# Attention, first 512 queries: a dummy product behind every row score of the first pairs

## What was changed

Seven dummy products of 512 columns a layer become thirteen: behind units 0 to 12 instead of behind 0, 2, ..., 12. Each is on partitions 0 to 47 and writes a bank that nothing reads at that time.

```diff
@@ -2766,7 +2766,7 @@
                     fill(x)
                     if pair == FIRST_PAIRS:
                         warm_halves(HALF, HALF // 2)
-                    elif x[1] % 2 == 0:
+                    else:
                         warm_half(0, PV_BANK, HALF)
             for x in tiles:
                 if x[0] == "turn":
```

## The program it belongs to

```python
B, L, _ = h.shape
qkv = (h @ Wqkv + bqkv).reshape(B, L, 3, H, HD)      # L = 1024, H = 16, HD = 16
q, k, v = jnp.moveaxis(qkv, 2, 0)
attn = jnp.einsum('blhd,bmhd->bhlm', q, k) * HD ** (-0.5)
attn = jax.nn.softmax(attn, axis=-1)
out = jnp.einsum('bhlm,bmhd->blhd', attn, v).reshape(B, L, D)
```

## Baseline

| what | value |
|---|---|
| time, median of 3 runs | 924.21 us (923.57 to 927.5) |
| the profiled execution: its time, and the span of its slowest core (core 2) | 928.51 us, 927.0 us |
| mean granted clock, cores 0 to 7 | 0.872 to 0.893 |
| PE, DVE, ACT busy over the span | 74%, 71%, 58% |
| granted clock, layer 1: 286 to 292.5 us, 292.5 to 300, 300 to 310, 310 to 315, 315 to 320 | 1.00, 0.84, 0.50, 0.88, 1.00 |
| granted clock, layer 2: 594 to 600 us, 600 to 606, 606 to 612, 612 to 618 | 1.00, 0.61, 0.53, 1.00 |
| L2749, the dummy products of both layers | 178, from 292.7 to 621.4 us |

### Its profile

One profiled execution on the slowest core, in us unless ns is written; L12 is line 12 of the kernel. 1 busy time (PEld: TensorE's weight loads), 2 busy tenths in 40 slices (PEclk: granted clock), 3 DMA queues, 4 the chain that ended last, 5 costly groups with the idle time before them and its releaser, 6 DMA issues. The chain is left out here.

```text
span 927.0 us, 16881 instructions; the slowest of 8 cores (918.3 to 927.0 us)
## 1 busy us (share of the span) xinstructions
PE 683.0 (74%) x5282; PEld 349.5 (38%) x5297; DVE 660.0 (71%) x1373; ACT 541.0 (58%) x687; POOL 257.6 (28%) x246
## 2 busy tenths in 40 slices
PE   1233573145769999999975796899999998565886
PEld 0112332122536433333333384643333334334474
DVE  3676757886685899999617557589999971887632
ACT  5867863126833388777871633337777787254422
POOL 1121336345744004000002643310350000354443
PEclk9997778557979799999996997989999999778897
DMA  8994000021035101000003103410100000021000
GB/s 263 333 316 172 0 1 1 0 89 60 1 99 114 36 2 36 2 2 2 1 2 78 70 2 109 107 43 2 36 2 2 2 2 2 30 118 42 0 1 12
DMA packets 18469, 50.78 MB, mean 55 GB/s; under 512 B 3904, under 2 KB 10957, under 8 KB 15950
## 3 DMA queue, kind: packets, MB, share of 16 engines
q1 hardware_dynamic: 18376, 49.70, 17.2%
q10 hardware_dynamic: 8, 0.00, 0.0%
HBM read 45.16 MB, written 4.47 MB: 54 GB/s over the span
## 5 line engine op out<-in xcount | busy, mean ns | idle before, releaser
L2865 ACT ACTIVATE arena<-ps 128x1024 f32<-128x1024 f32 x256 | 247.6, 1022 | 76.4 <-PE ps L2719 75.9
L2813 DVE TENSOR_REDUCE arena<-ps 128x1 f32<-128x512 f32 x448 | 276.2, 684 | 13.9 <-PE ps L2689 11.9
L2735 PE MATMUL ps<-arena 128*32 128x256 f32 x2048 | 158.6, 390 | 3.4 <-ACT arena L2865 1.5
L2689 PE MATMUL ps<-arena 48*128 48x512 bf16 x480 | 155.2, 392 | 1.9 <-DVE arena L2810 1.6
L2719 PE MATMUL ps<-arena 49*128 49x512 bf16 x512 | 114.7, 381 | 4.8 <-ACT arena L2865 4.1
L2689 PEld LDWEIGHTS ps<-arena 48*128 48x128 bf16 x480 | 41.6, 94 | 121.2 <-issue 117.0
L2018 POOL TENSOR_TENSOR arena<-arena,neghalf 128x4 f32<-128x4 f32 (+1 forms) x12 | 16.9, 1406 | 239.7 <-DVE arena L1984 130.7
L162 ACT ACT_TABLE_LOAD x15 | 19.2, 1283 | 98.0 <-PEq L2205 21.4
L2152 PE MATMUL ps<-arena,w 128*128 128x512 bf16 (+1 forms) x236 | 60.3, 418 | 17.0 <-DVE arena L2144 14.1
L2735 PEld LDWEIGHTS ps<-arena 128*32 128x32 f32 x2048 | 43.4, 108 | 69.6 <-issue 64.2
L2651 POOL COPY arena<-arena 128x64 f32<-128x64 f32 x64 | 11.6, 236 | 168.2 <-PE ps L2735 167.9
(11 more groups left out here) (389 smaller groups left out, 1226.9 us busy)
## 6 DMA issues: line engine op xcount, KB each, us to landing
arena<-in_ada_w SPq DMA_DIRECT2D x6, 1536.0 KB, 23.1
arena<-in_w SPq DMA_DIRECT2D x7, 1024.0 KB, 11.4
arena<-qk SPq DMA_DIRECT2D x72, 64.0 KB, 2.3
qk<-arena SPq DMA_DIRECT2D x16, 256.0 KB, 2.4
arena<-in_cond_w SPq DMA_DIRECT2D x1, 3584.0 KB, 12.7
arena<-in_w SPq DMA_DIRECT2D x3, 768.0 KB, 8.1
arena<-in_w SPq DMA_DIRECT2D x1, 2048.0 KB, 24.8
arena<-in_ada_w SPq DMA_DIRECT2D x1, 1792.0 KB, 9.7
```

What stands on the lines that cost most here:

```text
L2689: return nc.tensor.matmul(m.ps[:, bank:bank + BANK], q_st[rows, s, j // 2, q * P:(q + 1) * P], k_st[rows, s, j // 2, half * BANK:(half + 1 ...
L2735: mm = nc.tensor.matmul(m.ps[32 * j:32 * j + 32, PV_BANK + cols.start:PV_BANK + cols.stop], v_st[:, h // 2 % 2, t, j, :], prob[:, step % S ...
L2813: nc.vector.tensor_reduce(maxes[:, h % 2, col, half:half + 1], m.ps[:, bank:bank + BANK], AX.X, ALU.max).then_inc(maxed.sem, 1)
L2865: nc.scalar.activation(prob[:, step % SLOTS, 2 * r:2 * r + 2, :].rearrange("p j n -> p (j n)"), m.ps[:, (2 + 2 * r) * BANK:(4 + 2 * r) * B ...
```

## On the chip

About level: a run takes 0.22% less time than it did.

In 20 runs of each the changed kernel takes 922.54 us in the median, the kernel before 924.83 us; the ratio is 0.9978 (95% interval 0.9967 to 0.9988). Runs in which a whole die stood at a lower clock are left out of this ratio and of the experiments' ratios, and the experiments' times leave out everything of 928 us and more, where mostly two cores of a die stood at a lower clock.

The account below looks back on a forecast made before the run. DVE was taken to bound the stage at full clock, PE at half. Dummies cost +2 us if the clock falls (926.5 us), holding in both layers wins 7 (917 us); a partial hold, about -3, gives 921.5 us, range 915.5 to 927.5.

Parts of the forecast that it names:

- At full clock the added products are free.: Rounds of two units and a pair: with one added dummy, five products take 1.07 us, under DVE's 1.22 us.
- At half clock each costs 0.43 us.: Added dummies in slow rounds, two of layer 1's six and about three of layer 2's: +2 us in all.
- A held clock wins 3.5 to 4 us a layer.: First 16 maxima end about 2 us earlier, and the turn comes about 2 us sooner still.
- Seven us in all, from two layers.: Gain of 3.5 to 4 us a layer, 7 in all, on the path since units and key scores await the turn.
- Held in both layers: Case in which the clock holds in both attention layers: the kernel takes 917 us.
- The clock would hold in part of the layers and cores.: Added products close only part of the gaps, so the clock holds, or falls later, in part: about -3 us.
- The forecast of -3 us: Whole kernel: expected change from a clock holding or falling later in part of layers and cores; predicted time 921.5 us.

## Afterwards

### Why the prediction was right, and where it missed

The main cause of the outcome is TensorE's clock in layer 1's first pairs. Before, it fell to 0.50 there about 6 us behind the first pair and came back 13.7 us later (17.1 on one core), on 8 of 8 cores of the profiled execution. With the denser dummies it stayed at 1.00 on all 8, and the way from the first pair to the first key score went from 24.9 to 20.2 us. With the denser dummies in layer 1 alone the kernel took 921.8 us, beside 925.2 of the kernel before on the same chip; in layer 2 alone it took 924.2. These are medians of 7, 11 and 8 runs, and the intervals of both ratios hold 1; it is the traces that show the cause.

- *At full clock the added products are free.* Right. With the denser dummies in layer 2 alone, a core without any in layer 1 that kept its clock there needs 12.8 us to the turn and 7.4 behind it, exactly what the changed kernel needs. DVE's 1.22 us a round is the bound in both.
- *At half clock each costs 0.43 us.* Never seen: no core with the added products fell in any trace, 40 passes of layer 1 in five kernels (the change, the denser dummies in layer 1 alone, three added dummies in place of six, and the change with either of two delays behind layer 1's attention).
- *A held clock wins 3.5 to 4 us a layer.* Right in kind, small in size: 4.7 us. 1.6 came from earlier maxima, 1.8 from the shorter wait ahead of the turn (both in the sum), and another 1.3 behind the start of the turn, of which only the transposes' own 0.4 can be read off one row.
- *Seven us in all, from two layers.* This is the step that failed. The second layer's fall was read from the slowest core, and only that one core of eight had it; the middle core took 12.7 us to the turn there before and after. What the slowest core shows is a selection: the fall had added 3.1 us to its way to the turn. Held in both layers, the kernel was to take 917 us; the clock did hold in both, and it took 922.5.
- *The clock would hold in part of the layers and cores.* Missed: it held on all. The forecast of -3 us came out near the -2.3 measured by luck: too little hold was expected and too much gain in layer 2, two errors that cancel, and a loss that I had not priced took the rest.
- *The loss.* Between the attentions the middle core takes 116.9 us instead of 115.0. Work and order are the same there; the clock is not. The view of stretches, counted back alike from layer 2's first pair, core 3 before (115.0 us between the attentions) and core 5 after (118.1 us, over the middle core):

```profile
515.00:555.00 40.00, 37.32 (x271) 26.41 (x270) 23.72 (x50) 19.63 (x24) 26.82 (x20) 1.00 0.03 10
555.00:565.00 10.00, 4.28 (x23) 3.60 (x22) 6.62 (x22) 2.66 (x4) 4.40 (x5) 0.78 0.33 85
...
575.00:592.00 17.00, 15.52 (x121) 13.48 (x120) 9.91 (x18) 3.70 (x6) 0.00 (x0) 0.92 0.53 145
```

```profile
513.00:553.00 40.00, 36.91 (x264) 26.10 (x262) 22.31 (x49) 18.86 (x22) 24.26 (x18) 0.96 0.00 1
553.00:563.00 10.00, 4.59 (x18) 3.68 (x19) 6.68 (x23) 3.17 (x5) 4.96 (x5) 0.68 0.43 141
...
573.00:590.00 17.00, 15.53 (x116) 12.89 (x115) 8.96 (x17) 3.49 (x5) 0.00 (x0) 0.88 0.45 136
```

The granted clock is 0.96, 0.68 and 0.88 where it was 1.00, 0.78 and 0.92. The other cores bear this out. Over all traces without a delay, on the cores whose clock was at either 0.50 or 1.00 throughout, the stretch takes 117.5 us in the mean of the 17 cores that spend 34.1 us of it at half clock, 115.1 us on the 12 with 30.7 us, 114.2 us on the 8 with 27.3 us and 113.9 us on the one with 23.9 us. Before, 3 of 8 cores had the 34.1 us, after the change 5 of 8. So the loss goes with more time at half clock in this stretch. That holding the clock in layer 1 brings this about is less sure: the stretch takes 113.9 to 117.1 us, 115.1 in the mean, on the 12 cores whose clock fell ahead of it (the kernel before, and the denser dummies in layer 2 alone), and 112.5 to 118.4 us, 116.3 in the mean, on the 26 cores whose clock held. With a delay of 1.3 us behind layer 1 the changed kernel took 921.6 us, no more than with the denser dummies in layer 1 alone (921.8), and with one of 3.5 us 925.0 us, 3.2 more. That fits a loss by alignment, that is by where the sparse stretches stand against the moments at which the clock changes. It is supported and not shown: the stretch's own length with the short delay, 115.8 us, lies midway between what alignment and its absence would give, and the short delay's time rests on four runs.

Why layer 1 and not layer 2? Where the same sparse stretch stood against the last change of the clock goes far to tell whether it fell. That can be read on each core as the time from the last rise to 1.00 up to the first pair. Core 2 before (first pair at 291.6 us, the rise 21.3 us ahead of it) and, with the denser dummies in layer 2 alone, core 2 (first pair at 290.7 us, the rise 21.8 us ahead):

```profile
260.10:270.20 10.10, 5.47 (x17) 3.03 (x19) 8.93 (x24) 3.35 (x5) 6.21 (x5) 0.50 0.40 118
270.30:297.50 27.20, 24.95 (x174) 16.33 (x174) 14.19 (x32) 11.41 (x16) 7.27 (x20) 1.00 0.50 127
```

```profile
258.70:268.80 10.10, 5.13 (x16) 2.73 (x17) 9.26 (x25) 3.04 (x5) 6.22 (x6) 0.50 0.39 118
268.90:311.00 42.10, 39.27 (x297) 23.64 (x295) 28.18 (x65) 16.08 (x21) 11.37 (x21) 1.00 0.41 104
```

Of the 13 cores without added dummies in layer 1 whose clock had last risen 21.3 to 21.5 us ahead of the first pair 12 fell; of the 3 with 21.6 to 21.8 us none. With added dummies none of the 31 cores with 21.5 us or less fell, nor of the 9 others. With the start of the kernel before moved by 1.3 us the rise came 22.7 to 23.1 us ahead; the four cores with 22.7 to 22.8 fell, the four with 22.9 and more held. Layer 2 begins elsewhere: in its 16 passes without added dummies or a delay the rise came 24.7 us ahead on one core, which fell, and 15.3 to 17.0 us ahead on the other 15, of which one fell. So the place goes with the outcome and does not decide it alone: one core at 21.3 us held in layer 1, and in layer 2 one at 15.5 us fell beside others that held there. The Trainium skill, "TensorE: Matmul & The Clock Gate", section "What's actually happening", states that the observation of activity runs freely and does not start anew with the kernel. That the outcome goes with the place against the clock's last rise, and not with the stretch alone, agrees.

### What to carry to other kernels

Ahead of pricing a dip of the clock, count it over all cores: the slowest core may be the only one that had it, as in layer 2 here. Dummy products belong ahead of the moment of the fall, where the engine waits for another; three behind units 1, 3 and 5 held layer 1's clock on 8 of 8 cores as six did, and at full clock they were free. Of the 4.7 us that the held clock gave, the next stretch took back 1.9 on the middle core, so the gain is to be measured at the end of the kernel and not at the end of the stage.

### What the hardware showed that I had not expected

The clock fell without a long idle time ahead of it. In the 4.5 us ahead of the fall PE was busy for 3.61 us on the core that fell, with four gaps of 0.20 to 0.25 us in which it waited for DVE; the changed kernel had 4.10 us. The view of stretches, core 2 before and core 5 after:

```profile
293.00:297.50 4.50, 3.61 (x23) 1.34 (x21) 4.03 (x13) 3.44 (x5) 4.36 (x18) 1.00 0.61 122
```

```profile
293.00:297.50 4.50, 4.10 (x27) 1.70 (x27) 4.09 (x13) 3.51 (x5) 4.37 (x17) 1.00 0.51 129
```

And the same 3.61 us of 4.5, counted alike from the first pair, went with a held clock on another core, without added dummies in layer 1 (its first pair started at 290.7 us). Which of the two happens was not decided by this load alone:

```profile
292.10:296.60 4.50, 3.61 (x23) 1.34 (x21) 4.04 (x13) 3.44 (x5) 4.23 (x19) 1.00 0.65 118
```

Once down, the clock stayed at 0.50 for 13.7 us on a PE that was busy throughout, core 2 before:

```profile
298.00:311.00 13.00, 13.00 (x68) 6.44 (x66) 8.42 (x23) 3.96 (x5) 2.87 (x2) 0.50 0.09 17
```

The Trainium skill, "TensorE: Matmul & The Clock Gate", section "HAM oscillation — how this bites in real kernels", ties falls of the clock to waits for DMA in which PE stands idle. The fall measured here came with waits for DVE, none longer than 0.25 us.
